# Coarse attention scores of one head in each of four steps a turn, in place of two heads in two steps

## The edit

In the loop the coarse scores come one head at a time, in four steps, and each is followed by one of now three weighing steps; the last head comes after the third. The first five turns also issue single heads, with the work between them at the same places as before.

```diff
-PAIRS = ((0, 1), (2, 3))
+SINGLES = ((0,), (1,), (2,), (3,))
 LAG = 4
+STAGES = 3
...
     for step, (what, kc, q0, q1, col) in enumerate(steps):
-        if (step == 0) != (stage == 0):
+        if stage != min(step, STAGES - 1):
             continue
...
-    if stage == 0:
+    if stage < STAGES - 1:
         return
...
-        for i, pair in enumerate(PAIRS):
-            scores(part, at, b, g, pair)
-            if after and u < GROUPS:
-                after(u, i)
+        for i, single in enumerate(SINGLES):
+            scores(part, at, b, g, single)
+            if after and u < GROUPS and i % 2:
+                after(u, i // 2)
...
-        if u and part.kind != "causal":
-            weigh_pe(K, pe, turns, u - 1, wide, values, 0)
-        if u + AHEAD < len(turns):
-            scores(*turns[u + AHEAD], PAIRS[0])
-        if u and part.kind == "causal":
-            weigh_pe(K, pe, turns, u - 1, wide, values, 0)
-        if u:
-            weigh_pe(K, pe, turns, u - 1, wide, values, 1)
-        if u + AHEAD < len(turns):
-            scores(*turns[u + AHEAD], PAIRS[1])
-    for stage in range(2):
+        for i, single in enumerate(SINGLES):
+            if u + AHEAD < len(turns):
+                scores(*turns[u + AHEAD], single)
+            if u and i < STAGES:
+                weigh_pe(K, pe, turns, u - 1, wide, values, i)
+    for stage in range(STAGES):
         weigh_pe(K, pe, turns, len(turns) - 1, wide, values, stage)
```

## The program it belongs to

```python
# layer 0, heads of 8 columns: page mask, causal mask, no mask
a = softmax(mask(q @ k.T) * scale); o = a @ v
# layer 1, heads of 32 columns (_mha), twice
q = einsum('bsc,hcd->bhsd', ln(x), wq); k = einsum('btc,hcd->bhtd', ln(y), wk); v = ...
a = softmax(einsum('bhsd,bhtd->bhst', q, k) * D ** -0.5, axis=-1)
if causal:
    a = a * (t <= s)          # after the softmax
o = einsum('bhst,bhtd->bhsd', a, v)
x_out = x + o @ li1_w + li1_b
...
```

## Where the time went without the edit

| | before |
|---|---|
| median of three runs | 1652.31 us (1651.94 to 1652.32) |
| profiled execution | 1652.66 us, span 1651.1 us |
| TensorE matmul (PE) busy | 1388.7 us, 84% |
| VectorE (DVE) busy | 708.8 us, 43% |
| ScalarE (ACT) busy | 679.1 us, 41% |
| GpSimd (POOL) busy | 359.7 us, 22% |
| TensorE's share of the chain that ended last | 20%, of VectorE 4% |

### Its profile

One profiled execution on the slowest core, in us unless ns is written; L12 is line 12 of the kernel. 1 busy time (PEld: TensorE's weight loads), 2 busy tenths in 40 slices (PEclk: granted clock), 3 DMA queues, 4 the chain that ended last, 5 costly groups with the idle time before them and its releaser, 6 DMA issues. The chain is left out here.

```text
span 1651.1 us, 31375 instructions
## 1 busy us (share of the span) xinstructions
PE 1388.7 (84%) x12987; PEld 739.9 (45%) x12987; DVE 708.8 (43%) x1746; ACT 679.1 (41%) x949; POOL 359.7 (22%) x425
## 2 busy tenths in 40 slices
PE   4897997787999489278889898899688889898998
PEld 1554543454654378143453353336432443443345
DVE  5637661645663611153742662201345723743102
ACT  1353453142445122145565664223325656563222
POOL 4409300705700071300460003000000640003000
PEclk9798998798999589689999999999889999899999
DMA  2000001000000721100000003000000000011000
GB/s 73 2 2 2 3 2 47 1 2 1 2 2 2 252 56 47 52 1 0 2 2 0 1 2 116 0 0 1 21 0 0 2 2 1 1 56 61 0 0 13
DMA packets 14754, 34.37 MB, mean 21 GB/s; under 512 B 2801, under 2 KB 9682, under 8 KB 14050
## 3 DMA queue, kind: packets, MB, share of 16 engines
q1 hardware_dynamic: 11154, 26.92, 4.7%
q0 software_dynamic: 3456, 5.37, 1.3%
HBM read 26.91 MB, written 5.36 MB: 20 GB/s over the span
## 5 line engine op out<-in xcount | busy, mean ns | idle before, releaser
L784 ACT ACTIVATE prob<-ps 128x1024 f32<-128x1024 f32 (+1 forms) x320 | 282.9, 936 | 317.6 <-PE ps L755 254.4
L690 DVE TENSOR_REDUCE negrows<-ps 128x2 f32<-128x512 f32 x384 | 244.8, 687 | 84.7 <-PE ps L916 47.4
L798 POOL TENSOR_TENSOR kept<-prob,const 128x256 f32<-128x256 f32 x128 | 89.2, 729 | 418.2 <-ACT prob L784 382.0
L837 PE MATMUL ps<-prob,const 128*32 128x256 f32 (+1 forms) x2560 | 159.8, 362 | 0.0
L626 POOL TENSOR_SCALAR rounded_qk<-ya,early 128x256 bf16<-128x256 f32 x64 | 61.6, 967 | 245.4 <-ACT ya L459 126.4
L837 PE MATMUL ps<-prob,v 128*32 128x256 f32 (+1 forms) x1792 | 113.2, 347 | 1.0 <-ACT prob L784 1.0
L837 PEld LDWEIGHTS ps<-prob,const 128*32 128x32 f32 x2560 | 77.2, 110 | 48.9 <-issue 14.1
L1738 PE MATMUL ps<-xn,early 128*128 128x512 f32 x192 | 93.1, 614 | 5.1 <-ACT q L1834 5.1
L387 ACT ACTIVATE sq<-ps 128x512 f32<-128x512 f32 x56 | 33.4, 597 | 150.6 <-PE ps L358 150.6
L671 PE MATMUL ps<-rounded_qk 32*128 32x256 bf16 (+1 forms) x768 | 73.1, 275 | 20.5 <-DVE negrows L684 12.0
L690 DVE TENSOR_REDUCE maxes<-ps 128x3 f32<-128x384 f32 x128 | 64.1, 552 | 36.8 <-PE ps L671 36.8
(11 more groups left out here) (305 smaller groups left out, 2370.8 us busy)
## 6 DMA issues: line engine op xcount, KB each, us to landing
early<-in_feed SPq DMA_DIRECT2D x2, 3072.0 KB, 10.6
early<-in_moe SPq DMA_DIRECT2D x8, 512.0 KB, 11.5
late<-in_late SPq DMA_DIRECT2D x1, 3885.0 KB, 22.7
v<-x_kept SPq DMA_DIRECT2D x3, 512.0 KB, 8.0
early<-in_early SPq DMA_DIRECT2D x1, 1248.0 KB, 6.4
results<-xn SPq DMA_DIRECT2D x4, 270.0 KB
results<-xw SPq DMA_DIRECT2D x4, 270.0 KB
xw<-in_xT SPq DMA_DIRECT2D x4, 256.0 KB, 3.4
```

Of the source, the lines that this page charges most:

```text
L690: op = dve.tensor_reduce(to, src, AX.X, ALU.max, negate=True)
L784: act.activation(K.prob[:, slot(n, i), :, 0:w], K.ra_pair(part.name, "t", b, h)[:, :, 0:w], ACT.Exp, scale=scale).then_inc(*K.ra.free((par ...
L798: pool.tensor_tensor(K.kept[:, i, a, :, :], src, K.C("upper").unsqueeze(1).broadcast_to((P, 2, P)), ALU.mult).then_inc(*K.m.done("kept", p ...
L837: mm = pe.matmul(bank[32 * j:32 * j + 32, at + q0:at + q1], ones if at else value, moving, start=(first and step == 0), stop=(last and ste ...
```

## Timing with the edit

Run time went up by 2.1%.

The kernel got slower: 1684.92 us (median of four runs, 1680.57 to 1692.17) against 1652.12 us, a ratio of 1.021 with a 95% interval of 1.0186 to 1.0235. The profiled execution took 1683.79 us with a span of 1682.2 us, 31.1 us more than the span before. The mean granted clock of TensorE was 0.93 in both.

A forecast was written before the change was run, and what follows sets the result against it. TensorE was taken to bound the attentions. Added steps of 72 us less 30 us of recovered waits gave 42 us more, about 1695 us, range 1662 to 1728 us; slower had 0.86.

The forecast's parts named there:

- TensorE bounds the turns: Attentions: TensorE sets the pace; in a masked attention's steady turn of 3.86 us its only wait is 0.24 us.
- about 30 us of waits can be recovered: Ahead of the coarse scores: of TensorE's 40.8 us idle in the whole run, 30 us counted as recoverable.
- a single costs the same 0.32 us as a pair: Coarse scores: one head alone still has two rounds in one row block, so it costs a pair's 0.32 us.
- every turn pays about 0.6 us: Loop turns: four singles replacing two pairs add 0.64 us, plus one weighing entry, less end overlap; 72 us over 120 turns.
- a head alone loses its partner: Coarse scores: a pair's heads run side by side in two rounds of about 0.11 us; one head still needs two.
- The rival: Loop turns: each pays about 0.15 us, 18 us in all; waits give back 35 us; 1635 us; faster had 0.10.

## Afterwards

### Why the prediction came out nearly right, and where it was off

A turn of an attention holds exact and coarse scores, which sit in 32-row blocks of TensorE's array, and weighing products, which sit in 32-column blocks. A place is a point of the turn at which coarse scores are issued.

The main cause of the slower time is the number of places at which scores interrupt the weighing products, not that heads are issued one at a time. With the heads one at a time but back to back in the old two places the kernel took 1633.54 us, 1.1% less than the 1652.8 us before; the change, which differs from it only in spreading them over four places in the loop, took 1684.92 us. The spreading alone costs 51.4 us, the single heads alone give back 19.3 us, and the difference is the 32 to 33 us measured.

- **That TensorE bounds the turns** held. Its waits ahead of the coarse scores fell from 40.8 to 12.4 us, and yet the turns grew.
- **That about 30 us of waits can be recovered** held for the idle time, of which 28.4 us went away, but not for its worth. With the single heads at their old places 26.5 us of idle time went away and the total fell by only 19.3 us.
- **That a single costs the same 0.32 us as a pair** held where it stands between weighing products: 0.32 us to the next product. Going over from the weighing adds 0.12 us (0.57 instead of 0.45 us for eight weighing products), so a place costs about 0.44 us, and 0.35 us with the causal attention's own, narrower scores. The Trainium skill's page "TensorEngine Tiling (Array Packing)", section "Key Properties", says that a change of tiling mode drains the engine. The trace agrees in that both changes show extra time: eight weighing products hold their place for 0.12 us longer when scores follow, and four score products hold theirs for 0.33 us when weighing follows and for 0.23 us when products in row blocks follow.
- **That every turn pays about 0.6 us** failed as a size: this is the term that was mis-sized. 72 us were forecast for 120 turns; the spreading costs 51.4 us, 0.43 us a turn. The step that failed is to price the four singles almost alike, with only a little taken off where they stand next to the exact scores. A new place in the middle of the weighing costs more than the 0.32 us, and the two at the ends together cost no more than the pair that stood there: in the cross-attention the way from the last scores through the exact scores to the weighing takes 1.40 us with a single on either side, and 1.42 us with a pair ahead. So its turn pays for one place, 3.75 to 4.18 us. Layer 1's masked attention pays 0.22 us (3.75 to 3.97 us): there the second of two heads back to back still waited about 0.2 us, and this wait is gone. Only the causal attention pays for two new places, as its old ones stood ahead of and behind all weighing: 3.50 to 4.19 us in its first eleven turns, 3.53 to 4.41 us in a steady one of the last five, which make the next attention's wider scores.
- **The reason given, that a head alone loses its partner,** failed in part. A head's coarse scores are two products, one after the other; alone they do take as long as a pair's four, but two singles issued one after the other still overlap: their four products last 0.39 to 0.41 us where no bank is waited for, a pair's 0.39 us. What is lost is lost only when other work stands between them.
- The rival, that the 0.32 us is mostly a fixed change between row and column blocks and that the ends hide, so that a turn pays 0.15 us and the kernel gains, was right that the ends hide and that one head costs a place as much as two do. It was wrong about the middle, where each new place costs its 0.44 us. With heads 1 and 2 as a pair, and so with three places, the kernel took 1655.31 us.

The forecast was 72 - 30 = 42 us, and 32.8 us came. Both terms were too large, by 20.6 and 10.7 us, and the two errors partly cancel; that much of the nearness is luck.

### What to carry to other kernels

Count how often a stream of products changes between row blocks and column blocks; here each new place in the middle of the weighing cost 0.35 to 0.45 us whether it carried one head or two, so work of one layout belongs together. Finer hand-over (one bank, one wait per head) and finer interleaving are two changes: the first alone was worth 1.1% here, the second took 3.1% away. Scores that stand next to products of the same layout cost less: one head ahead of the exact scores and one behind them took 1.40 us with them, a pair ahead of them 1.42 us.

### What was not expected of the hardware

Products in different row blocks of TensorE's array did not start in program order. After the change, the last head's second product (839.07) starts later than three shift products (838.95) that the program issues behind it, and the fourth shift product starts at 839.17, after it. The trace does not name the blocks; that the three are those of the free row blocks, and the fourth that of the busy one, follows from the order in the program. The last exact product, 0.2 us behind the others, then starts together with the first single of the next turn (both 840.04), which is how the two ends overlap. It is also why two heads issued one after the other finish as fast as an interleaved pair: their four products start at 213.553, 213.560, 213.672 and 213.680 us, and the last two are those that signal a finished head.
